# Handing tiles from stage to stage in SBUF, the second batch first, and moving loads and splits ahead of the stage that needs them

### What is the reference?

```python
def attn(x, Wq, Wk, Wv, Wo, bo):                       # 16 heads of 32, 4 key/value groups
    scores = jnp.einsum('bqgsd,bkgd->bgsqk', q, k) / sqrt(32)      # causal
    ctx = jnp.einsum('bgsqk,bkgd->bqgsd', softmax(scores), v).reshape(b, n, 512)
    return ctx @ Wo + bo

def ffn(x, gamma, beta, mu, scale, W1, b1, W2, b2):
    x_ln = layernorm(x) * gamma + beta
    logits = jnp.einsum('bnd,des->bnes', l2norm(x_ln, -1) * scale, l2norm(mu, 0))
    dispatch = softmax(logits, axis=1)                  # over the 2048 tokens
    combine = softmax(logits.reshape(B, N, E * S), -1)  # over the 2048 slots
    slot_in = jnp.einsum('bnd,bnes->besd', x_ln, dispatch)
    h = gelu(jnp.einsum('besd,edh->besh', slot_in, W1) + b1)
    slot_out = jnp.einsum('besh,ehd->besd', h, W2) + b2
    return jnp.einsum('bsd,bns->bnd', slot_out.reshape(B, E * S, D), combine)

x = layernorm(x + attn(x, ...))
x = layernorm(x + ffn(x, ...))
```

### What was edited?

- Buffers that one stage fills and a later one uses are allocated outside the stages, and the semaphores of stores that land late are handed on, so the wait for them stands in the next stage instead of before the barrier.
- `attention` loads `Wo`, makes its high halves on ScalarE and its low halves on GpSimd, and loads the first 256 tokens of the context for `post`. The fill of the two extra key rows moves into `projections`.
- `post` writes the unit rows and the normalised rows of batch 1 (the rows in four quarters each) into the SBUF buffers of `slots` instead of DRAM; those of batch 0 still go to DRAM. It also loads the first `mu`, `b1` and the slot norms for `slots`, and the bias row first.
- `slots` and `combine` take batch 1 first. For their second batch `slots` loads rows from DRAM as before. The splits of the rows and of `mu` stand at other places in the walks of ScalarE and VectorE.
- During its last units `slots` loads what `combine` needs first: all 16 slot outputs of its first batch (the high halves issued by SyncE, the low halves by GpSimd), four tiles of logits and the largest logits.

```diff
 # projections
-            for m in range(NF):
-                sp.wait_ge(s_ohi[m], 16 * NBLK)
-                sp.wait_ge(s_olo[m], 16 * NBLK)
-            for j in range(2):
-                sp.wait_ge(s_ov[j], 16 * NBLK // 2)
-            sp.wait_ge(s_first, 16 * 10 * QB)
...
+            dve.memset(first[2][QROWS:MROWS, :].bitcast(F32), 1.0).then_inc(s_rows, 1)
 # attention
+            for m in range(GROUPS + 1):
+                sp.wait_ge(s_ohi[m], 16 * NBLK)
+                sp.wait_ge(s_olo[m], 16 * NBLK)
+            for j in range(2):
+                sp.wait_ge(s_ov[j], 16 * NBLK // 2)
             sp.dma_start(mu_sq[:, :], d["mu_sq"]).then_inc(s_nin, 16)
+            sp.dma_start(w_raw[:, :, :], Wo.rearrange("(g p) c -> p g c", p=P)).then_inc(s_wo, 16)
...
+                    if a == NBK - QB:
+                        sp.wait_ge(s_st[0], 16 * (QB * GROUPS // 2))
+                        sp.dma_start(c_first[:, :, :], d["ctx"][0, :, :, 0:2 * P].rearrange("g p n -> p g n")).then_inc(s_cin, 16)
...
             sp.wait_ge(s_nout, 16)
-            for r in range(2):
-                sp.wait_ge(s_st[r], 16 * NBK // 2)
+            sp.wait_ge(s_cin, 16)
...
                     normalise(a)
+                    if a in WEIGHT_BLOCKS:
+                        g = WEIGHT_BLOCKS.index(a)
+                        pool.wait_ge(s_whi, g + 1)
+                        pool.tensor_tensor(w_lo[:, g, :], w_raw[:, g, :], w_hi[:, g, :], ALU.subtract).then_inc(s_wlo, 1)
...
+            pe.wait_ge(s_first, 16 * 10 * QB)
...
+                    if h == 0 and a in WEIGHT_STEPS:
+                        g = WEIGHT_STEPS.index(a)
+                        act.wait_ge(s_wo, 16)
+                        act.activation(w_hi[:, g, :], w_raw[:, g, :], ACT.Copy).then_inc(s_whi, 1)
 # post
             def store_xl(n):
                 sp.wait_ge(s_xl, n + 1)
-                sp.dma_start(d["xl"][n, :, :], xl[n % R4][:, :]).then_inc(o_xl[n % R4], 16)
+                if n >= NT:
+                    j, p = (n - NT) // 4, (n - NT) % 4
+                    for t in range(4):
+                        sp.dma_start(kept_xl[p * 32:(p + 1) * 32, 4 * j + t, :].bitcast(F32),
+                                     xl[n % R4][t * 32:(t + 1) * 32, :]).then_inc(o_xl[n % R4], 16)
+                    return
+                sp.dma_start(d["xl"][n], xl[n % R4][:, :]).then_inc(o_xl[n % R4], 16)
...
-                sp.dma_start(d["xT"][n, :, :, :], xt[n % R4][:, :, :]).then_inc(o_t[n % R4], 16)
+                to = d["xT"][n] if n < NT else kept_xT[:, n - NT, :].rearrange("p (c t) -> p c t", c=DC).bitcast(F32)
+                sp.dma_start(to, xt[n % R4][:, :, :]).then_inc(o_t[n % R4], 16)
+
+            sp.dma_start(bo_r[:, :], bo.partition_broadcast(P)).then_inc(s_bo, 16)
             load(0)
...
+                if i == TT:
+                    fetch_kept()
...
-            for r in range(R4):
-                for o in (o_x1, o_xl, o_t):
-                    sp.wait_ge(o[r], 16 * TT // R4)
+            sp.wait_ge(s_kept, 48)
...
-            for g in range(GROUPS):
-                act.wait_ge(s_w[g], 16)
-                act.activation(w_hi[:, g, :], w_raw[:, g, :], ACT.Copy).then_inc(s_whi, 1)
...
-            for g in range(GROUPS):
-                dve.wait_ge(s_whi, g + 1)
-                dve.tensor_tensor(w_lo[:, g, :], w_raw[:, g, :], w_hi[:, g, :], ALU.subtract).then_inc(s_wlo, 1)
 # slots
             def load_rows(j):
                 def part(n):
-                    if starts(n):
-                        if n > 0:
-                            sp.wait_ge(s_prod, 4 * n - JG + j + 1)
+                    if starts(n) and n > 0:
+                        sp.wait_ge(s_prod, 4 * n - JG + j + 1)
...
+            def next_logits(n):
+
+                if n == UNITS - 1:
+                    sp.wait_ge(s_ex, 4 * UNITS)
+                    sp.wait_ge(s_most, 4 * UNITS)
+                    sp.wait_ge(o_l, 16 * UNITS)
+                    sp.wait_ge(o_m, 16)
+                    for k in range(4):
+                        sp.dma_start(logit[:, k, :], d["logit"][k, :, bass.ds(0, BLK)]).then_inc(s_next, 16)
+                    sp.dma_start(kept_top[:, :], d["top"][0, 0:TG, :].rearrange("t p -> (t p)").partition_broadcast(P)).then_inc(s_next, 16)
+
+            def next_slots(n):
+
+                if n == UNITS - 1:
+                    sp.wait_ge(s_log, 4 * UNITS)
+                    sp.wait_ge(o_so, 32 * E)
+                    for e in range(E):
+                        sp.dma_start(kept_xT[:, e, :].bitcast(F32), d["so"][0, 0, :, e, :]).then_inc(s_next, 16)
...
-            sp.wait_ge(o_l, 16 * UNITS)
-            sp.wait_ge(o_so, 32 * UNITS)
-            sp.wait_ge(o_m, 16 * B)
...
+            sp.wait_ge(s_next, 16 * (E + 5))
...
+            pool.wait_ge(s_log, 4 * UNITS)
+            pool.wait_ge(o_so, 32 * E)
+            for e in range(E):
+                pool.dma_start(kept_hi[:, e, :].bitcast(F32), d["so"][0, 1, :, e, :]).then_inc(s_next_lo, 16)
+            pool.wait_ge(s_next_lo, 16 * E)
...
 # ScalarE's walk in slots
-            walk([(3, slot_in), (2, rows_hi(0, False)), (1, copy(0)), (2, rows_hi(1, False)), (3, slot_in_hi), (1, copy(1)), (2, split_hi(0)),
-                  (2, rows_hi(2, False)), (1, copy(2)), (3, gelu), (2, rows_hi(3, False)),
-                  (2, split_hi(1)), (1, copy(3)), (1, exp(0)), (1, exp(1)), (2, split_hi(2)), (1, exp(2)), (1, exp(3)),
-                  (0, vectors_hi), (0, unit_rows_hi(0)), (0, unit_rows_hi(1)), (3, out_hi), (2, split_hi(3)),
+            walk([(3, slot_in), (1, copy(0)), (3, slot_in_hi), (1, copy(1)), (2, split_hi(0)), (2, rows_hi(0, False)),
+                  (1, copy(2)), (3, gelu), (2, rows_hi(1, False)), (2, split_hi(1)), (1, copy(3)), (2, rows_hi(2, False)), (0, vectors_hi), (1, exp(0)), (1, exp(1)),
+                  (2, split_hi(2)), (2, rows_hi(3, False)), (1, exp(2)), (1, exp(3)), (2, split_hi(3)),
+                  (0, unit_rows_hi(0)), (0, unit_rows_hi(1)), (3, out_hi),
                   (0, unit_rows_hi(2)), (0, unit_rows_hi(3))]
 # combine
-            load(0)
-            load_top(0)
-            load_slots(sp, 0, 0)
-            for n in range(1, STEPS + 2 * U + 3):
+            o_l, o_so, o_m = handed
+            sp.wait_ge(o_l, 16 * B * E)
+            sp.wait_ge(o_so, 32 * B * E)
+            sp.wait_ge(o_m, 16 * B)
+            for n in range(STEPS + 2 * U + 3):
```

More of the change, by code:

```diff
@@ L75, in three_passes, with projections @@
     return pe.matmul(out, w_lo, m_hi, start=False, stop=stop)
-def projections(nc, sems, x, Wq, Wk, Wv, mu, d, first):
+def projections(nc, sems, x, Wq, Wk, Wv, mu, d, first, handed):
     with ExitStack() as ctx:
@@ L367 @@
 SUMS_TO = [sum(ADDS[qb] > 0 for _, qb in BLOCKS[:n + 1]) for n in range(NBK)]
+WEIGHT_STEPS = [FIRST[8 + g] for g in range(GROUPS)]
+WEIGHT_BLOCKS = [12 + 4 * g for g in range(GROUPS)]
 def first_query(s):
@@ L591, in transfers, with attention @@
     return sorted(plan().moves, key=lambda x: x[0])
-def attention(nc, sems, d, first):
+def attention(nc, sems, Wo, d, first, handed, ready, s_st):
     with ExitStack() as ctx:
@@ L615, in attention @@
         mu_sq = al.sbuf("p2_mu_sq", [P, E * S])
+        w_hi, w_lo, c_first = ready
+        w_raw = al.sbuf("p2_w_o", [P, GROUPS, D])
+        s_ohi, s_olo, s_ov, s_first = handed
         n_len, n_max, n_inv = (al.sbuf(f"p2_{n}", [P, E]) for n in ("slot_length", "slot_max", "slot_inv"))
@@ L935, with post @@
 TT_ALL = TOK // P
-def post(nc, sems, x, Wo, bo, gamma, beta, scale, d):
+def post(nc, sems, x, bo, gamma, beta, scale, mu, b1_t, d, kept, ready, s_ctx_st, stored):
     with ExitStack() as ctx:
@@ L971, in post @@
         s_xn, s_tr, s_xt = sem("xn"), sem("transposed"), sem("xt")
-        o_x1, o_xl, o_t = ([sem(f"{n}{r}") for r in range(R4)] for n in ("x1_out", "xl_out", "t_out"))
+        o_x1, o_xl, o_t = stored
         block = ctx.enter_context(nc.Block())
@@ L976, in post, with fetch_kept @@
         TT = TT_ALL
+        kept_xT, kept_xl, kept_mu, kept_b1, kept_inv = kept
+        s_kept = sem("kept_mu")
+        rows_stored = lambda n: 16 * (n // R4 + 1 + 3 * max(0, (n - NT) // R4 + 1))
         @block.sync
         def _(sp):
+            def fetch_kept():
+                sp.dma_start(kept_mu[:, :, :], mu.rearrange("(c p) e s -> p e c s", p=P)[:, 0, :, :]).then_inc(s_kept, 16)
+                sp.dma_start(kept_b1[:, :], b1_t).then_inc(s_kept, 16)
+                sp.dma_start(kept_inv[:, :], d["inv"]).then_inc(s_kept, 16)
             def load(k):
                 b, m, r = k // (NT // 2), k % (NT // 2), k % C3
-                if k >= C3:
+                if k > C3:
                     sp.wait_ge(s_clo, 2 * (k - C3) + 2)
-                sp.dma_start(c_raw[r][:, :, :], d["ctx"][b, :, :, bass.ds(m * 2 * P, 2 * P)].rearrange("g p n -> p g n")).then_inc(s_c[r], 16)
+                if k == NT // 2:
+                    for half in range(2):
```

(80 more changed lines are left out.)

102 lines of the change are left out of this document (51 added, 51 removed).

### Where does the old version spend its time?

The page is one execution under the profiler, slowest core; times in us unless marked ns, Lnnn a source line. Parts: engine busy times, 40 slices in busy tenths (PEclk is TensorE's granted clock), DMA queues, the critical chain, the costliest instruction groups (busy, mean ns, idle before and its releaser), DMA issues. The chain is left out here.

```text
span 2611.5 us, 39531 instructions
## 1 busy us (share of the span) xinstructions
PE 2472.7 (95%) x13218; PEld 1725.6 (66%) x13218; DVE 1745.1 (67%) x3729; ACT 1447.1 (55%) x2780; POOL 1637.5 (63%) x1681
## 2 busy tenths in 40 slices
PE   8989999999999999996976999997999998799998
PEld 6865555555555555544755888886888886688886
DVE  3348887878787778744975565666665564577776
ACT  3214566666666666664874565566565563454553
POOL 4304868687776777786955766764767664355553
PEclk9978999999999999998988999998999998899999
DMA  7851121212112121104976454566444543875453
GB/s 241 287 154 37 35 60 39 64 33 66 46 51 61 46 50 49 39 9 145 348 257 163 151 161 129 163 201 177 147 153 134 163 143 109 297 229 144 138 156 102
DMA packets 237834, 337.98 MB, mean 129 GB/s; under 512 B 56608, under 2 KB 102720, under 8 KB 233408
## 3 DMA queue, kind: packets, MB, share of 16 engines
q1 hardware_dynamic: 201296, 294.72, 36.9%
q0 software_dynamic: 34688, 38.87, 5.1%
q10 hardware_dynamic: 1648, 1.88, 0.2%
HBM read 184.83 MB, written 116.42 MB: 115 GB/s over the span
## 5 line engine op out<-in xcount | busy, mean ns | idle before, releaser
L834 ACT ACTIVATE p_probs<-p_ps_s 128x512 f32<-128x512 f32 (+3 forms) x1280 | 596.8, 538 | 339.3 <-PE p_ps_s L766 329.5
L1360 POOL DMA_DIRECT2D p_eT<-p_ex x1024 | 538.6, 535 | 304.1 <-DVE p_ex L1624 252.2
L861 DVE TENSOR_REDUCE p_parts<-p_ps_m 128x1 f32<-128x512 f32 x768 | 472.1, 680 | 91.1 <-PE p_ps_m L753 90.8
L722 POOL TENSOR_TENSOR p_added<-p_added,p_probs 128x2048 f32<-128x2048 f32 x112 | 513.5, 4585 | 20.7 <-ACT p_probs L834 8.4
L753 PE MATMUL p_ps_m<-k_m,q 96*128 96x512 f32 (+3 forms) x1280 | 476.8, 403 | 13.0 <-PEq L1893 7.5
L766 PE MATMUL p_ps_s<-q,k_e 98*128 98x512 f32 (+3 forms) x1280 | 450.1, 381 | 2.2 <-ACT p_probs L834 2.2
L753 PEld LDWEIGHTS p_ps_m<-k_m,q 96*128 96x128 f32 x1280 | 242.6, 192 | 186.7 <-DVE p_parts L861 89.4
L766 PEld LDWEIGHTS p_ps_s<-q,k_e 98*128 98x128 f32 x1280 | 238.1, 190 | 135.1 <-issue 56.7
L785 PE MATMUL p_ps_c<-p_probs,v_e 128*32 128x512 f32 (+3 forms) x2560 | 287.5, 540 | 3.7 <-POOL p_probs L707 3.7
L865 DVE CUSTOM_DVE_ANT_0 p_masked<-p_ps_m,p_mask 128x384 f32<-128x384 f32 (+3 forms) x512 | 223.8, 487 | 98.8 <-PE p_ps_m L753 95.3
L1754 POOL TENSOR_TENSOR p_acc<-p_acc,p_lg 128x512 f32<-128x512 f32 x112 | 162.3, 1449 | 153.4 <-ACT p_lg L1806 150.4
(11 more groups left out here) (179 smaller groups left out, 4444.5 us busy)
## 6 DMA issues: line engine op xcount, KB each, us to landing
logits_t<-p_logit SPq DMA_DIRECT2D x32, 1024.0 KB, 5.0
p_eT<-p_ex POOLq DMA_DIRECT2D x1024, 32.0 KB, 2.0
p_lg<-logits_t SPq DMA_DIRECT2D x128, 256.0 KB, 3.7
q<-q_t SPq DMA_DIRECT2D x96, 256.0 KB, 4.6
p_w_raw<-L_ffn_W_dram SPq DMA_DIRECT2D x64, 256.0 KB, 5.4
p_so<-slot_out SPq DMA_DIRECT2D x32, 512.0 KB, 6.4
p_x<-L_attn_x_dram SPq DMA_DIRECT2D x32, 256.0 KB, 5.5
q_t<-p_f_hi SPq DMA_DIRECT2D x32, 256.0 KB, 5.4
```

What stands on the lines that cost most here:

```text
L722: pool.tensor_tensor(a[:, :, :], first[:, :, :], probs[s % RING][:, :, :], ALU.add).then_inc(s_add, 1)
L834: act.activation(probs[s % RING][:, h, q0:BLK], ps_s[:, u % ST_BANKS, q0:BLK], ACT.Exp).then_inc(s_exp, 1)
L861: dve.tensor_reduce(to, bank, AX.X, ALU.max).then_inc(s_taken, 1)
L1360: pool.dma_start(eT[r][p * QD:(p + 1) * QD, i, :, :], ex[i * QD:(i + 1) * QD, 2 * r:2 * r + 2, bass.ts(p, P)]).then_inc(s_eT[r], 16)
```

### What were the times without the change?

| what | value |
|---|---|
| time, median of 3 runs | 2615.49 us (2615.22 to 2616.9) |
| profiled execution, its time | 2613.21 us |
| its span | 2611.5 us |
| TensorE busy (matmul) | 2472.7 us, 95% of the span |
| VectorE, GpSimd, ScalarE busy | 67%, 63%, 55% |

### What did the forecast say?

The prediction took TensorE as full inside the stages, with gains only from idle time at joints and in slots' first units: 3 + 6 + 6 + 9 + 12 + 3 = 39 us, less 2, so 2615.5 - 37 = 2578 us, range 2568 to 2596.

### What happened to the run time?

Change in run time: -1.5%.

The kernel takes 2576.0 us (median of 4 runs, 2574.7 to 2577.9) against 2615.4 us (median of 4, 2613.3 to 2616.9): a ratio of 0.9851, interval 0.9834 to 0.9868, 39.3 us or 1.5% less. The profiled execution's span is 2576.2 us, and TensorE's matmuls are busy for 2466.6 us of it.

The account below looks back on a forecast made before the run.

Parts of the forecast that it names:

- 3 us before attention: Joint from projections to attention: the wait for landed stores goes, about 4 of 7.5 us; late squares of mu leave 3.
- 6 before post: Joint from attention to post: context and split weights lie ready, so about 6 of 14.2 us go.
- 6 before slots: Joint from post to slots: the wait for stores and the reloading of unit rows go, 6 of 12.0 us.
- 9 before combine: Joint from slots to combine: first logits and slot outputs are already there, so 9 of 17.5 us go.
- 12 for the rows in SBUF: Start of slots: ScalarE's row splits run back to back without DRAM loads, about 12 us sooner; TensorE had stood 14.5 us.
- 3 for a sooner split of `mu`: In slots: the earlier split of mu gives some 3 of the 6.2 us that TensorE waited.
- the 2 us set aside for what the change adds: Taken off the sum for weight splits on GpSimd, three more DMA issues a tile in half of post, 8 MB loaded late.
- TensorE as full inside the stages: Inside the stages TensorE is full and that work unchanged; only idle time at joints and in slots' first units shrinks.
- "a little" for the change of batch: In slots, at the change of batch: a little gain may follow, given no figure.
- none of the additions should bind: Added weight splits, DMA issues in post and 8 MB of loads in the last two units should not limit the kernel.
- case for a slower end: Last units' 8 MB delay exponentials and barrier, post's quarter moves fall behind VectorE: 45 us lost, 2624 us; slower, chance 0.03.

### Why was the prediction right, and where its steps were not?

The forecast of 2578 us was 2 us from the measured 2576.0 us, and most of that closeness is luck. Of the six gains that it added up (3 us before attention, 6 before post, 6 before slots, 9 before combine, 12 for the rows in SBUF, 3 for a sooner split of `mu`), the first and the last came to nothing; the 2 us set aside for what the change adds were too few by about 10; and the largest gain, some 18 us, was not in the sum.

**The main cause was not in the sum.** About half of the 39.3 us gained is the new order of the parts in the walks of ScalarE and VectorE in slots: added alone to the kernel before, it took 18.5 us off (2613.8 to 2595.3 us), and with it alone put back the changed kernel lost 17.6 us (2593.6 us). Some 9 us of it are 0.3 us and more in every unit (24.83 us with the old order put back, 24.48 us with the new). About half of that is one entry: the fourth split of the exponentials stood behind a running maximum and a slot output's split on VectorE, and became ready 0.05 us before the product that takes it started; it is now ready 1.1 us ahead. With that entry alone put back a unit took 24.67 us and the kernel 2585.2 us; which entries make the other half of it was not tried.

The other 9 us lie at the change of batch, 96.5 us before and 87.6 us after. There the same entry stood behind unit rows' splits, TensorE waited 3.2 us for it, and putting it back returned 4.5 of the 8.9 us. The rest goes with ScalarE, which stood 3.5 and 4.3 us for rows on their way from DRAM with a slot input's split behind them, while TensorE waited 6.9 us; with the whole old order put back it waited 4.5 us there again, but this part was not undone by itself.

The prediction read TensorE as full inside the stages, gave the new order 3 us for the sooner split of `mu`, and had only "a little" for the change of batch, which its sum leaves out. That first reading is the step that failed: a stand of 0.3 us in each unit is in no wait row, only in the distance from unit to unit. The sooner split of `mu` gained nothing at the start of slots: with the new walks alone, TensorE waited less for `mu` (2.5 us instead of 6.2) and more for the first exponentials (20.1 us instead of 14.5), and the start took 62.9 us against 63.1 us.

The slot input's split, at 1811.65 us on ScalarE, stood behind two waits for rows that it did not need. The Trainium skill says in "PSUM — Partial Sum Buffer", section "Engine vs sequencer instructions", that the queues of ScalarE, VectorE and GpSimd are strict FIFO. The trace agrees.

**The rows in SBUF: the mechanism held, and its price was overlooked.** Forecast were 12 us at the start of slots from rows that need no loading. With those rows sent through DRAM again, the start took 64.4 us instead of 50.5 us, so they are worth 13.9 us there. The whole kernel lost only 7.6 us in that run (2583.6 us), because the joint between post and slots shrank from 14.9 to 6.7 us at the same time.

**That joint was forecast to shrink by 6 us, and grew by 2.9 us** (12.0 to 14.9). The failed step is the sentence that none of the additions should bind, the three more DMA issues a tile among them. With one store a tile instead of four moves the idle was 6.7 us, so without the moves the joint shrinks by 5.3 us, close to the forecast, and the moves take 8.2 us back. The moves and the store carry the same bytes; with eight other issues moved to ScalarE the idle was 10.6 us. SyncE took 3.7 us to issue a tile's moves and stores, 4.4 us with its share of the loads, where post made a tile in 3.8 us; it issued without a break for 72 us and ended 15.4 us after the last tile's rows were ready, and slots' first product came 5.5 us behind the last issue. The prediction named the moves falling behind in its case for a slower end, but put no price on them in its sum.

The Trainium skill, "DMA: Bandwidth & Descriptors", section "Issuing engines are not separate DMA queues", says that issuing from several engines saves only the time it takes to initiate a DMA, usually small beside the DMA itself. The first half agrees with the run that moved eight issues of about 0.6 us (4.3 us less idle); the second fits less well at this place, where one issue took 0.6 us and a move landed 2.0 us after it (the median of the 32 moves from 1320 us on), and a tile needed four of them, 2.4 us of issuing.

**The joint before attention was to give 3 us and gave nothing that lasts.** Its idle fell from 7.5 to 3.6 us, but TensorE then waited 2.8 us for the squares of `mu`, whose load still follows the wait for the last stores. The prediction saw that wait and counted 1 us for it. Attention ended between 1199.7 and 1202.7 us in five executions that start it early, and between 1199.5 and 1201.6 us in three that do not; what takes the remaining 1 us back was not looked into.

**The joints before post and combine went as forecast:** 6 us of 14.2 were counted and 6.7 came off, 9 of 17.5 and 10.1 came off. In the last units some 4 us went back, where ScalarE waited 5.7 us for weights whose loads were issued right behind those of the slot outputs. What is left of 39.3 us after the walks (17.6) and the rows with their price (7.6) is 14.1 us; these two joints less that loss make 13 us by the trace. They were not undone in a run of their own, so this part is argued and not shown.

### What carries over to other kernels?

In engines that work in order, the part that TensorE's next product takes should stand ahead of parts that this product does not need, be they parts of every unit or of one unit in sixteen; whether it does shows in the distance between the same instruction of successive units, not in the list of waits. A tile handed over in SBUF saves its reload, but count the issues of the queue that moves it, loads included, against the pace at which tiles arrive, over the whole stage and in the drain, where that pace is fastest. Where a stage is let in early, look for the next thing that still waits for what the barrier waited for.

### What did the runs show of the hardware that was not expected?

The same matmuls of a unit took 24.33 us with the new walks alone and 24.48 us in the changed kernel, with the clock granted in full and no wait row of TensorE in both. Ten units of the kernel with the new walks alone (stretch, its us, then busy us of PE, PEld, DVE, ACT and POOL, granted clock, DMA share, GB/s):

```profile
1498.20:1741.60 243.40, 243.40 (x1151) 203.17 (x1150) 146.89 (x270) 144.11 (x260) 170.42 (x325) 1.00 0.49 152
```

And of the changed kernel:

```profile
1482.63:1727.42 244.79, 244.79 (x1151) 203.08 (x1150) 146.97 (x270) 144.18 (x260) 170.70 (x324) 1.00 0.49 152
```

It is no hidden stand at one place: from one matmul's start to the next the two kernels differ by 7 ns or less everywhere in the unit. With the rows sent through DRAM the changed kernel's unit stayed at 24.48 us, and with the rows' loads issued sooner the other one's stayed at 24.33 us. What differs besides is where operands lie in SBUF; whether that is the cause was not tried. Over the steady units it is about 4 us.
